# First layernorm: normalising product on GpSimd, ones set between tiles, eight tiles of x in flight

**Profile.** One profiled execution on the slowest core, in us unless ns is written; L12 is line 12 of the kernel. 1 busy time (PEld: TensorE's weight loads), 2 busy tenths in 40 slices (PEclk: granted clock), 3 DMA queues, 4 the chain that ended last, 5 costly groups with the idle time before them and its releaser, 6 DMA issues.

```text
span 2262.1 us, 28590 instructions; the slowest of 8 cores (2252.2 to 2262.1 us)
## 1 busy us (share of the span) xinstructions
PE 1807.8 (80%) x6976; PEld 613.9 (27%) x6976; DVE 1682.6 (74%) x1703; ACT 2061.1 (91%) x2270; POOL 2003.8 (89%) x1094
## 2 busy tenths in 40 slices
PE   4867878788777877788777777787777879998798
PEld 2412222222222222222222222222222222222244
DVE  8757777777777787777777787777777777776565
ACT  3679999999999999999999999999999999999611
POOL 0169999999999999999999999999999999999830
PEclk9979997999999998999899998999899995555799
DMA  6420101010010101010000001010100007000211
GB/s 178 140 48 1 24 1 25 1 24 1 1 25 1 24 1 25 1 24 1 15 10 10 15 1 24 1 24 1 24 1 15 2 1 191 1 0 1 93 71 80
DMA packets 16013, 63.63 MB, mean 28 GB/s; under 512 B 2800, under 2 KB 3184, under 8 KB 14576
## 3 DMA queue, kind: packets, MB, share of 16 engines
q1 hardware_dynamic: 13408, 51.33, 7.9%
q0 software_dynamic: 2448, 10.49, 2.8%
HBM read 50.93 MB, written 8.39 MB: 26 GB/s over the span
## 4 chain that ended last, share of the span: by engine, by line
ACT 47%; issue 33%; PE 13%; DVE 5%; ACTq 1%; POOL 1%; DMA 1%; SPq 0%; DVEq 0%; POOLq 0%
ACT yr L657 23%; ACT yr L668 22%; PE pp L275 3%; PE pS L424 3%; PE pp L447 2%; DVE yr L525 2%; PE pS L333 2%; PE pA L402 1%; ACT sE L678 1%; POOL wr L737 1%; ACTq L652 1%; ACT sq L663 1%; DVE bns L509 1%; PE pS L295 0%; PE pA L285 0%
## 5 line engine op out<-in xcount | busy, mean ns | idle before, releaser
L737 POOL TENSOR_TENSOR wr<-yr 128x1024 bf16<-128x1024 f32 x1024 | 1904.9, 1890 | 60.2 <-ACT yr L668 56.1
L525 DVE SCALAR_TENSOR_TENSOR yr<-yr,pS 128x1024 f32<-128x1024 f32 x1024 | 1249.8, 1221 | 494.7 <-ACT yr L657 486.4
L668 ACT ACTIVATE yr<-yr 128x1024 f32<-128x1024 f32 x1024 | 1112.0, 1086 | 1.0 <-DVE yr L525 1.0
L657 ACT ACTIVATE yr<-pS 128x1024 f32<-128x1024 f32 x1024 | 1072.3, 1047 | 28.7 <-PE pS L333 26.2
L333 PE MATMUL pS<-Qh,Kh 68*128 68x512 bf16 x2048 | 694.7, 424 | 403.1 <-DVE yr L525 385.9
L402 PE MATMUL pA<-wr,Vs 128*128 128x512 bf16 x2048 | 699.2, 427 | 2.2 <-POOL wr L737 2.2
L333 PEld LDWEIGHTS pS<-Qh,Kh 68*128 68x128 bf16 x2048 | 145.5, 99 | 922.7 <-issue 900.1
L402 PEld LDWEIGHTS pA<-wr,Vs 128*128 128x128 bf16 x2048 | 208.4, 106 | 342.8 <-issue 176.3
L275 PE MATMUL pp<-XnT,Wkq 128*128 128x512 bf16 x768 | 236.0, 397 | 2.7 <-ACT XnT L641 2.5
L275 PE MATMUL pp<-XnT,Wvg 128*128 128x512 bf16 x768 | 218.6, 392 | 0.8 <-ACT Vs L626 0.8
L275 PEld LDWEIGHTS pp<-XnT,Wkq 128*128 128x128 bf16 x768 | 76.9, 101 | 101.1 <-issue 19.7
(11 more groups left out here) (55 smaller groups left out, 679.6 us busy)
## 6 DMA issues: line engine op xcount, KB each, us to landing
xst<-x SPq DMA_DIRECT2D x32, 512.0 KB, 4.4
Kh<-st SPq DMA_DIRECT2D x16, 512.0 KB
xt<-x SPq DMA_DIRECT2D x16, 512.0 KB, 13.8
y<-xt SPq DMA_DIRECT2D x16, 512.0 KB, 2.7
Wkq<-w_kq POOLq DMA_DIRECT2D x8, 512.0 KB, 5.2
Wvg<-w_vg POOLq DMA_DIRECT2D x8, 512.0 KB, 5.2
Qh<-st SPq DMA_DIRECT2D x16, 256.0 KB
wffn<-w_ffn SPq DMA_DIRECT2D x1, 4096.0 KB, 23.9
```

What stands on the lines that cost most here:

```text
L525: vector.scalar_tensor_tensor(out=yr[:, o:o + 1024], in0=yr[:, o:o + 1024], scalar=0.5 / EPS, in1=pS[u % 2][:], op0=ALU.add, op1=ALU.mult) ...
L657: scalar.activation(out=yr[:, o:o + 1024], in_=pS[u % 2][:], func=AF.Abs_reciprocal_sqrt).then_inc(s_p1, 1)
L668: scalar.activation(out=yr[:, o:o + 1024], in_=yr[:, o:o + 1024], func=AF.Abs_reciprocal_sqrt, bias=EPS * EPS, scale=2.0 * EPS).then_inc(s ...
L737: gpsimd.tensor_tensor(out=wr[u % (2 * YB)][:], in0=yr[:, o:o + 1024], in1=yr[:, o:o + 1024], op=ALU.mult).then_inc(s_sq, 1)
```

**Old kernel.**

| what | us |
|---|---|
| time, median of 3 runs | 2264.36 (2261.16 to 2264.57) |
| the profiled execution: its own time, and its span | 2263.88, 2262.1 |
| busy share of TensorE, VectorE, ScalarE, GpSimd in the span | 80%, 74%, 91%, 89% |
| two halves of a tile's statistics, VectorE, at 61.34 us | 1.29 |
| normalising product of a tile, VectorE, at 62.97 us | 0.81 |
| GpSimd, product of two 128x1024 f32 tensors, mean | 1.89 |
| GpSimd, square of 128x512 bf16, mean | 1.04 |
| a V projection on TensorE at 59.79 us, and the one four tiles on at 70.86 us | 11.07 apart |
| first scores of the attention, TensorE | start at 128.24 |

**Task.**

```python
x = x + attn(layernorm(x), W_in, b_in, W_out, b_out)   # x: (4, 4096, 1024)
x = x + einsum('bsi,oi->bso', layernorm(x), sign(weight))

def layernorm(x):            # no gain, no bias
    return (x - mean(x)) / sqrt(var(x) + 1e-5)

def attn(X, ...):            # 16 heads, Q, K, V and G of 64 columns each
    Q, K, V, G = split(X @ W_in + b_in)
    W = (1e-4 + cdist(Q, K)) ** -2
    W = W / (1e-4 + sum(W, axis=-1))
    return (G * (W @ V)) @ W_out + b_out
```

**Change tried.** GpSimd does the product of the first layernorm, with `mean` and `rstd` of four buffers each; its squares are threaded between the tiles. VectorE's six memsets of ones move from the start to behind the tiles 8, 11, 14, 17, 20 and 23. Eight buffers hold x instead of four.

```diff
--- before.py
+++ after.py
@@ -25,6 +25,7 @@
 NACC = HEADS * 4
 GPP = 24
 YB = 5
+XR = 8
 LAG = 7
 SQD = 2
 B0 = 3
@@ -105,9 +106,11 @@
     nc.const_aps.register(F32, LNEPS, cst[:, 1:2])
     nc.const_aps.register(F32, EPS * EPS, cst[:, 2:3])
 
-    xst = [at(f"xst{i}", [128, D], F32, o_yr + 4096 * i) for i in range(4)]
-    xn = [at(f"xn{i}", [128, D], BF16, o_yr + 16384 + 2048 * i) for i in range(2)]
-    bns = [at(f"bns{i}", [128, 12], F32, o_yr + 20480 + 64 * i) for i in range(2)]
+    xst = [at(f"xst{i}", [128, D], F32, o_yr + 4096 * i) for i in range(XR)]
+    xn = [at(f"xn{i}", [128, D], BF16, o_yr + 32768 + 2048 * i) for i in range(2)]
+    bns = [at(f"bns{i}", [128, 12], F32, o_yr + 36864 + 64 * i) for i in range(2)]
+    mvh = [at(f"mvh{i}", [128, 2], F32, o_yr + 36992 + 32 * i) for i in range(4)]
+    rsh = [at(f"rsh{i}", [128, 1], F32, o_yr + 37120 + 32 * i) for i in range(4)]
     mv = [at(f"mv{i}", [128, 2], F32, o_lns + 32 * i) for i in range(2)]
     rs = [at(f"rs{i}", [128, 1], F32, o_lns + 64 + 32 * i) for i in range(2)]
 
@@ -132,7 +135,7 @@
         return es.enter_context(nc.semaphore(name))
 
     s_cst = sem("cst_loaded")
-    s_xld = [sem(f"x_loaded{i}") for i in range(4)]
+    s_xld = [sem(f"x_loaded{i}") for i in range(XR)]
     s_ms = sem("ones_set")
     s_bn = sem("bn")
     s_rstd = sem("rstd")
@@ -224,9 +227,9 @@
         sync.dma_start(out=cst[:], in_=cst_h).then_inc(s_cst, 16)
         sync.dma_start(out=ident[:], in_=identb_h).then_inc(s_cst, 16)
         for t in range(NT):
-            if t >= 4:
-                sync.wait_ge(s_xn, t - 3)
-            sync.dma_start(out=xst[t % 4][:], in_=x_h[t * 128:(t + 1) * 128, :]).then_inc(s_xld[t % 4], 16)
+            if t >= XR:
+                sync.wait_ge(s_xn, t - XR + 1)
+            sync.dma_start(out=xst[t % XR][:], in_=x_h[t * 128:(t + 1) * 128, :]).then_inc(s_xld[t % XR], 16)
             if t == 3:
                 sync.dma_start(out=bias[:], in_=bias_h).then_inc(s_cst, 16)
                 sync.dma_start(out=esum[:], in_=esum_h).then_inc(s_cst, 16)
@@ -458,14 +461,6 @@
             ffn(t)
 
     def vector_prog(vector):
-        def norm(t):
-            vector.wait_ge(s_rstd, t + 1)
-            vector.wait_ge(s_bn, 3 * t + 3)
-            if t >= 2:
-                vector.wait_ge(s_pt, t - 1)
-            vector.tensor_scalar(out=xn[t % 2][:], in0=xst[t % 4][:], scalar1=mv[t % 2][:, 0:1],
-                                 scalar2=rs[t % 2][:], op0=ALU.subtract, op1=ALU.mult).then_inc(s_xn, 1)
-
         def evac(q, gi, src):
             kind, n = group_of(gi)
             b0 = 4 * q + "KQVG".index(kind)
@@ -498,20 +493,22 @@
                 vector.scalar_tensor_tensor(out=hl[:, 512:1024], in0=src[0:24, :], scalar=cst[0:24, 3:4],
                                             in1=hl[:, 0:512], op0=ALU.mult, op1=ALU.subtract).then_inc(s_hl, 1)
 
-        for i in range(2):
-            vector.memset(Vs[i][:].rearrange("p (t c) -> p t c", c=192)[:, :, 64:128], 1.0).then_inc(s_ms, 1)
-            vector.memset(Kh[i][64:68, :], 1.0).then_inc(s_ms, 1)
-            vector.memset(Qh[i][64:68, :], 1.0).then_inc(s_ms, 1)
-        for t in range(NT + 1):
-            if t < NT:
-                vector.wait_ge(s_xld[t % 4], 16 * (t // 4 + 1))
-                for half in range(2):
-                    vector.bn_stats(out=bns[t % 2][:, 6 * half:6 * half + 6],
-                                    in_=xst[t % 4][:, 512 * half:512 * (half + 1)]).then_inc(s_bn, 1)
-                vector.wait_ge(s_bn, 3 * t + 2)
-                vector.bn_aggr(out=mv[t % 2][:], in_=bns[t % 2][:]).then_inc(s_bn, 1)
-            if 1 <= t <= NT:
-                norm(t - 1)
+        def set_ones(k):
+            i, what = k // 3, k % 3
+            dst = (Vs[i][:].rearrange("p (t c) -> p t c", c=192)[:, :, 64:128], Kh[i][64:68, :], Qh[i][64:68, :])[what]
+            vector.memset(dst, 1.0).then_inc(s_ms, 1)
+
+        for t in range(NT):
+            vector.wait_ge(s_xld[t % XR], 16 * (t // XR + 1))
+            for half in range(2):
+                vector.bn_stats(out=bns[t % 2][:, 6 * half:6 * half + 6],
+                                in_=xst[t % XR][:, 512 * half:512 * (half + 1)]).then_inc(s_bn, 1)
+            vector.wait_ge(s_bn, 3 * t + 2)
+            if t >= 4:
+                vector.wait_ge(s_xn, t - 3)
+            vector.bn_aggr(out=mvh[t % 4][:], in_=bns[t % 2][:]).then_inc(s_bn, 1)
+            if 8 <= t < 26 and t % 3 == 2:
+                set_ones((t - 8) // 3)
             if t == 3:
                 vector.wait_ge(s_cst, 64)
                 vector.tensor_scalar(out=bq2[:], in0=bias[:, 1:2], scalar1=-2.0, scalar2=None,
@@ -631,9 +628,9 @@
         for t in range(NT + 5):
             if t < NT:
                 scalar.wait_ge(s_bn, 3 * t + 3)
-                if t >= 2:
-                    scalar.wait_ge(s_xn, t - 1)
-                scalar.activation(out=rs[t % 2][:], in_=mv[t % 2][:, 1:2], func=AF.Abs_reciprocal_sqrt,
+                if t >= 4:
+                    scalar.wait_ge(s_xn, t - 3)
+                scalar.activation(out=rsh[t % 4][:], in_=mvh[t % 4][:, 1:2], func=AF.Abs_reciprocal_sqrt,
                                   bias=LNEPS).then_inc(s_rstd, 1)
             if 2 <= t < NT + 2:
                 k = t - 2
@@ -710,13 +707,28 @@
         gpsimd.dma_start(out=Wkq[:], in_=wkq_h[0]).then_inc(s_wkq, 16)
         gpsimd.dma_start(out=Wvg[:], in_=wvg_h[0]).then_inc(s_wvg, 16)
 
-        for m, g in enumerate(PRO_SUMS):
-            c0 = (0 if g[0] == "K" else SLEN) + g[1] * 512
-            gpsimd.wait_ge(s_e0, PRO_IDX[g] + 1)
+        def norm(t):
+            gpsimd.wait_ge(s_rstd, t + 1)
+            if t >= 2:
+                gpsimd.wait_ge(s_pt, t - 1)
+            gpsimd.tensor_scalar(out=xn[t % 2][:], in0=xst[t % XR][:], scalar1=mvh[t % 4][:, 0:1],
+                                 scalar2=rsh[t % 4][:], op0=ALU.subtract, op1=ALU.mult).then_inc(s_xn, 1)
+
+        def first_square(m):
+            kind, n = PRO_SUMS[m]
+            c0 = (0 if kind == "K" else SLEN) + n * 512
+            gpsimd.wait_ge(s_e0, PRO_IDX[PRO_SUMS[m]] + 1)
             if m >= 2:
                 gpsimd.wait_ge(s_ksum, m - 1)
             gpsimd.tensor_tensor(out=sq[:, (m % 2) * 512:(m % 2) * 512 + 512], in0=st[:, c0:c0 + 512],
                                  in1=st[:, c0:c0 + 512], op=ALU.mult).then_inc(s_ksq, 1)
+
+        for t in range(NT + 5):
+            if t < NT:
+                norm(t)
+            if t >= 3 and PRO[t - 3] in PRO_SUMS:
+                first_square(PRO_SUMS.index(PRO[t - 3]))
+
         gpsimd.wait_ge(s_e0, GPP)
         gpsimd.dma_start(out=Wkq[:], in_=wkq_h[1]).then_inc(s_wkq, 16)
         gpsimd.dma_start(out=Wvg[:], in_=wvg_h[1]).then_inc(s_wvg, 16)
```

**Estimate beforehand.** The prediction took TensorE to pace the first layernorm stage after four tiles. 5 us at the start, nothing in the middle and 2 us in the last twelve tiles made about -7 us: 2257 us, between 2250 and 2264 us.

**Effect.** New time over old: 1.0226, so slower.

| | before | after |
|---|---|---|
| time, median, us | 2263.86 | 2312.19 |
| ratio | | 1.0226, interval 1.0179 to 1.0273 |
| profiled execution, span, us | 2262.1 | 2310.2 |
| first scores of the attention, median of the 8 cores, us | 125.85 | 175.45 |

The kernel is 48 us slower. The first scores, where the first stage hands over, come 49.6 us later; behind them the median core takes 2132.8 us against 2130.7 us. So all but about 2 us of what the median core loses lies in the first stage. In part of the runs one die ran at a lower clock and took longer; the ratios and times given here leave out those in which a whole die was clearly slower, and values of single cores come from a die without it.

What follows compares the result with a forecast made beforehand.

Steps and rivals of the forecast that it cites:

- The price of the pass: First layernorm: one GpSimd normalising pass a tile, put between 0.81 and 1.89 us, reckoned at 1.3 to 1.9 us.
- In the middle nothing is gained: First layernorm stage, TensorE setting the pace: GpSimd's at most 9.6 us per four tiles stays under TensorE's 11.1 us.
- The start: Ahead of the first projection: esum holds the first root to 19.1 us; projection starts near 28 us, 5 us sooner.
- the last twelve tiles: First stage's end: VectorE's 2.35 us a tile gives way to GpSimd's 1.4 to 2.2; gains 0 to 4, say 2.
- The way to a slower kernel: First stage: a GpSimd pass of about 2.8 us ends projections near 122, not 112 us; time about 2274 us; slower 0.11.
- The later stages only shift: Behind the first layernorm stage: the later stages only move in time, with no gain of their own.

**Why the prediction was wrong.**

The prediction said 2257 us, 7 us faster than before; measured were 2312.19 us, 48 us slower (ratio 1.0226, 1.0179 to 1.0273). The main cause: one normalising pass on GpSimd takes 3.77 us, and 32 of them with ten squares of 1.03 us between them fill GpSimd from 20.7 to 151.3 us, in a stage that TensorE had held at some 2.8 us a tile; the last tile had been normalised at 102.1 us before. The first scores of the attention moved from 125.85 to 175.45 us (medians of the cores), and what lies behind them took about 2 us longer. With this pass alone put into the kernel before, the first scores came at 175.6 us, so it is enough; with a two-input product of 1.89 us in its place, which leaves the normalisation out, the ratio to the kernel before was 1.0007 (0.9972 to 1.0042), so the loss needs that price.

- **The price of the pass was the step that failed.** No row had this operation on GpSimd, and the prediction put it between VectorE's 0.81 us for the same operation and GpSimd's 1.89 us for a product of two tensors of the same size, with nothing to bear it out but that it reads one tensor and not two. The runs show the opposite order: two tensors and one operation 1.89 us, one tensor and one operation 2.83 us, one tensor and two operations 3.77 us. The 1.89 us was taken as an upper bound and was half the price. The Trainium skill, "GPSIMD Engine Reference", section "Engine selection", says of elementwise work on this engine that "1-input is roughly line-rate" and that two inputs are about twice as slow as on VectorE. The trace disagrees with the first for this operation: 3.77 us against VectorE's 0.81 us, 4.6 times; no run here shows the second.
- **"In the middle nothing is gained", because four tiles take GpSimd at most 9.6 us against TensorE's 11.1 us.** With 3.77 us a pass it is 4 x 3.77 + 2 x 1.03 = 17.1 us, and the trace shows it: a V projection starts at 70.00 us and the one four tiles on at 87.06 us, 17.06 us apart, where 11.07 us lay between two such before. In the 62 us from 33 us on, GpSimd was busy for all 62 and TensorE for 43.7, against 59.2 before. The comparison was the right one; its input was wrong.
- **The start.** The prediction had the load of esum, issued behind four tiles, hold back the first reciprocal root to 19.1 us, however early the memsets go, and the first projection come 5 us sooner. The wait was there and ended ScalarE's idle time, but the root came at 19.94 to 21.13 us on the eight cores, hardly earlier than before (20.34 to 20.36 us): esum took 14.6 to 16.3 us to land, where the prediction had 14.2 us. Whether the eight tiles in flight delayed it is open: over all runs it took 13.9 to 16.3 us with eight in flight and 13.7 to 14.8 us with four. So the gain was too large even at the price assumed. With the 1.89 us product in the pass's place, the first tile was turned at 22.22 to 23.35 us on four cores that had 22.66 us before, not 1.5 to 2.2 us earlier, and their first projection came 1.7 to 3.0 us earlier, not 5. Their last tile was turned 1.3 to 2.6 us earlier, so the 2 us that the prediction added for the last twelve tiles did not show either.
- **The way to a slower kernel** was named with the right mechanism, a pass of about 2.8 us that makes GpSimd the pace, but its time of 2274 us was too low. With one of the two operations left out the pass took 2.83 us; the first scores came at 145.6 us, 20 us later than before, and the one run took 2287.85 us. GpSimd's last pass ended at 124.2 us on the slowest core, near the 122 us that the prediction had for the end of its work. It had set that against the end of the projections, 112 us; but the last normalised tile of before was ready at 102.1 us, and the last projections come behind it in either kernel.
- **The later stages only shift:** this held to about 2 us. Median span less median first scores is 2130.7 us before and 2132.8 us after.

The other two parts of the change play no visible role in the outcome. Without the move to GpSimd they cost time: with the product back on VectorE, the memsets still between the tiles and eight tiles in flight, TensorE waited 17 us for VectorE behind the first tile (5 us before), and the kernel was 0.9% slower than before. The six memsets take 14 us of VectorE there, which is near the 15.1 us by which the first scores came later than before; that they are the cause is argued, since the memsets and the eight tiles in flight were not tried apart.

**What to carry to other kernels.**

The price of an operation on another engine is not bounded by a different operation of the same size on that engine: on GpSimd count operations and form, not tensors read (as far as the four forms measured here go), and where no row has the price, give the range a far end and work out at which price the moved work becomes the new pace. Here TensorE gives four tiles 11.1 us and two squares take 2.1 us of it, so GpSimd becomes the pace from about 2.25 us a pass on, by this estimate, not far above the 1.89 us taken as the upper bound. Taking a long piece of work off the start gains only up to the next wait in line: here a load of 18 KB, queued behind four tiles, landed no more than 1 to 2.5 us after the time at which the moved memsets had ended before. When the end of a moved chain is compared, compare the same point of it before and after, with the tail behind both.

**What the runs showed of the hardware.**

- On GpSimd, 128x1024 f32 to bf16: a product of two tensors 1.89 us, a tensor with one operation against an operand of each partition 2.83 us, with two operations 3.77 us, with two operations and constant operands 3.62 us. VectorE does the two operations in 0.81 us.
- These passes agree within 12 ns in each run, and those that run while VectorE stands idle are no shorter.
- TensorE's granted clock was 0.94 of full speed (2.4 GHz) from 33 to 95 us and 0.75 from 113 to 153 us, averages over its two levels, in stretches in which it waited between tiles; from 33 to 95 us it had been 1.00 before, when TensorE was busy for 59.2 of the 62 us. Seven of the 24 projections of the first pair, each after a wait of 2.35 to 4.20 us for the tile ahead of it, took 2.86 to 3.62 us where the others took 1.9 us; before it was two of 24. That is about 10 us beside 69.1 us in which TensorE waited for normalised tiles, so GpSimd, and not the clock, set the pace.
